# A first mixture of experts run on sorted tokens: seven tiles of 128 rows, each with one expert's weights

## The edit

Only one expert's output of a token is used, and the change computes only that one. After the gate, products with 0/1 matrices count each token's rank within its expert (`rank`), and VectorE works out a slot for each token, with each expert's tokens starting at a multiple of 128. That needs at most seven tiles of 128 slots. GpSimd scatters the 512 rows of `za` to HBM by four indirect DMAs of 128 rows, and SyncE loads the sorted rows back (`zs`). GpSimd gathers, for each tile, the up and down weights and biases of the tile's expert (128 rows of 1156 fp32 numbers) from HBM into one of three places (`wg`). TensorE transposes the seven tiles (`zsT`) and runs four up and four down products of 128x128 for each, in four items. The results are stored to HBM (`ys`), and four indirect DMAs gather them back in token order (`yg`) for the sum (`y0`). The weights of the first mixture are no longer loaded ahead, the masks are gone, and both scratch arrays are cleared ahead by SyncE (`unsorted`). The down products no longer use the accumulation bank. The string `TURNS` is another one, with a letter `w` for the weight gathers.

```diff
+HIDE = HID0 // E0
+SORTED = T // 128 + E0 - 1
+WEIGHTS_OF_EXPERT = 2 * HIDE + 128 + HIDE // 128
...
+PLACES_OF_EXPERTS = 3
...
-CHAIN += [("woT", 1), ("wo", 1), ("z2T",), ("gate0",), ("ohT",)]
-CHAIN += [("moe0", n) for n in range(HT // 2)] + [("woT", 0), ("wo", 0), ("y0",)]
+CHAIN += [("woT", 1), ("wo", 1), ("z2T",), ("gate0",), ("rank",), ("zs",), ("zsT",)]
+CHAIN += [("up", n) for n in range(4)] + [("woT", 0), ("wo", 0), ("yg",), ("y0",)]
 CHAIN += [(kind,) for kind in "ln1 xn1 hT gate1 hid met route logm vT qk2".split()]
 CHAIN += [("moe1", HT), ("glu", HT), ("topk",), ("v2",), ("combT",)]
 CHAIN += [(kind, n) for n in range(HT) for kind in ("moe1", "glu", "comb")] + [("y1",), ("woT", 2), ("wo", 2)]
-DOWN = [("down0", n) for n in range(HT // 2)] + [("down1", n) for n in (HT, *range(HT))]
-STREAMS = dict(c=CHAIN, d=DOWN, m=sum((max_items(u) + [("mrow", u)] for u in range(len(UNITS))), []),
+DOWN = [("down0", 0), ("down0", 1), ("ys", 0), ("down0", 2), ("down0", 3), ("ys", 1)]
+DOWN += [("down1", n) for n in (HT, *range(HT))]
+WEIGHT_READS = [("wg", n) for n in range(4)]
+STREAMS = dict(c=CHAIN, d=DOWN, w=WEIGHT_READS, m=sum((max_items(u) + [("mrow", u)] for u in range(len(UNITS))), []),
...
+def sorted_tiles(n):
+    return range(2 * n, min(2 * n + 2, SORTED))
+def gathered(item):
+    turn = GATHERS[item]
+    same = [i for i, n in GATHERS.items() if n % PLACES_OF_EXPERTS == turn % PLACES_OF_EXPERTS and n <= turn]
+    return turn % PLACES_OF_EXPERTS, 16 * sum(len(sorted_tiles(i[2])) for i in same)
...
+        self.z2s, self.zs, self.ysb, self.yt = (self.zaT, self.zbT), (self.rq, self.rk), (self.rq, self.zaT), self.zbT
+        self.hid0 = ((self.t2, za_flat), (tokens_flat(self.xn), self.rk))
...
+        wexp = sb("wexp", [128, PLACES_OF_EXPERTS, 2, WEIGHTS_OF_EXPERT])
...
-        MOE0 = [(gate0, m0_gate), (only, one_expert), (b2row, m0_b2), (up0, m0_up), (down0, m0_down)]
+        MOE0 = [(gate0, m0_gate), (tok_before, earlier_b), (tok_every, every_b)]
...
+                        for unsorted in zs:
+                            sp.dma_start(unsorted, zeros).then_inc(sem["unsorted"], 16)
...
+                elif kind == "zs":
+                    sp.wait_ge(e["scattered"], 16 * TT)
+                    for n, first, tiles in ((0, 0, TT), (1, TT, SORTED - TT)):
+                        sp.dma_start(m.zs[n][:, 0:tiles * 128].rearrange("p (k c) -> p k c", k=tiles),
+                                     zs[b][first * 128:(first + tiles) * 128].rearrange("(k p) c -> p k c", p=128))\
+                            .then_inc(e["sorted"], 16)
+                elif kind == "ys":
+                    n = item[2]
+                    freed(sp, ("down0", b, 2 * n), ("down0", b, 2 * n + 1))
+                    first, tiles = ((0, TT), (TT, SORTED - TT))[n]
+                    sp.dma_start(ys[b][first * 128:(first + tiles) * 128].rearrange("(k p) c -> p k c", p=128),
+                                 m.ysb[n][:, 0:tiles * 128].rearrange("p (k c) -> p k c", k=tiles))\
+                        .then_inc(e["y_stored"], 16)
...
-                elif kind == "ohT":
+                elif kind == "rank":
                     bank = claim_bank(item)
                     pe.wait_ge(e["onehot"], 1)
+                    flat = m.onehot[:].rearrange("p t e -> p (t e)")
+                    nc.tensor.matmul(bank[:, 0:TT * E0], tok_before[:], flat, start=True, stop=False)
+                    for away in range(1, TT):
+                        nc.tensor.matmul(bank[:, away * E0:TT * E0], tok_every[:], flat[:, 0:(TT - away) * E0],
+                                         start=False, stop=(away == TT - 1))
                     for t in range(TT):
-                        mm = nc.tensor.transpose(bank[0:64 + E0, t * 128:(t + 1) * 128], m.chosen[:, t, :], ident[:])
+                        mm = nc.tensor.matmul(bank[:, TT * E0:(TT + 1) * E0], tok_every[:], m.onehot[:, t, :],
+                                              start=(t == 0), stop=(t == TT - 1))
                     mm.then_inc(sem["full"], 1)
-                elif kind == "moe0":
-                    n = item[2]
-                    if n == 0:
-                        pe.wait_ge(sem["moe0_in"], 16 * len(MOE0))
-                        freed(pe, ("ohT", b))
+                elif kind == "zsT":
                     r = claim(item)
-                    expert = 2 * n // (HT // E0)
-                    for i in range(2):
-                        nc.tensor.matmul(PS[:, r + i, :], up0[:, 2 * n + i, :], m.z2T, start=True, stop=False)
-                    for i in range(2):
-                        mm = nc.tensor.matmul(PS[:, r + i, :], stack_of(only, i, 64)[:, expert, :],
-                                              stack_of(m.others, i, 64), start=False, stop=True)
+                    pe.wait_ge(e["sorted"], 32)
+                    for k in range(SORTED):
+                        mm = nc.tensor.transpose(PS[:, r + k // TT, (k % TT) * 128:(k % TT) * 128 + 128],
+                                                 sorted_part(m.zs, k), ident[:])
+                    mm.then_inc(sem["full"], 1)
+                elif kind == "up":
+                    r = claim(item)
+                    if item[2] == 0:
+                        freed(pe, ("zsT", b))
+                    place, landed = gathered(("wg",) + item[1:])
+                    pe.wait_ge(sem[f"expert{place}"], landed)
+                    for i, k in enumerate(sorted_tiles(item[2])):
+                        w = weights_of(item, i)
+                        for h in range(HIDE // 128):
+                            mm = nc.tensor.matmul(PS[:, r + i, h * 128:h * 128 + 128], w[:, h * 128:h * 128 + 128],
+                                                  sorted_part(m.z2s, k), start=True, stop=True)
                     mm.then_inc(sem["full"], 1)
                 elif kind == "down0":
                     n = item[2]
-                    if n == 0:
-                        claim_acc(item)
-                        freed(pe, ("ohT", b))
-                        nc.tensor.matmul(ACC, b2row[:], m.ohT, start=True, stop=False)
-                    freed(pe, ("moe0", b, n))
-                    for i in range(2):
-                        mm = nc.tensor.matmul(ACC, down0[:, 2 * n + i, :], m.hid0[n % 2][i],
-                                              start=False, stop=(2 * n + i == HT - 1))
-                    mm.then_inc(e["hid0_used"], 1)
-                elif kind in ("y0", "y1"):
-                    acc = ("down0", b, 0) if kind == "y0" else ("moe1", b, HT)
-                    pe.wait_ge(sem["acc_free"], ACCS[acc] + 1)
+                    bank = claim_bank(item)
+                    freed(pe, ("up", b, n))
+                    for i, k in enumerate(sorted_tiles(n)):
+                        w, hidden = weights_of(item, i), m.hid0[n % 2][i]
+                        for h in range(HIDE // 128):
+                            mm = nc.tensor.matmul(bank[:, i * 128:i * 128 + 128], hidden[:, h * 128:h * 128 + 128],
+                                                  w[:, HIDE + h * 128:HIDE + h * 128 + 128], start=(h == 0),
+                                                  stop=(h == HIDE // 128 - 1))
+                    mm.then_inc(sem["full"], 1)
...
-                elif kind == "moe0" and item[2] % 2 == 0:
+                elif kind == "zsT":
+                    r, free = full(item)
+                    act.activation(m.z2s[0], PS[:, r, :], ACT.Copy, scale=norm2).then_inc(free, 1)
+                    rest = (SORTED - TT) * 128
+                    act.activation(m.z2s[1][:, 0:rest], PS[:, r + 1, 0:rest], ACT.Copy, scale=norm2).then_inc(free, 1)
+                elif kind == "up":
                     n = item[2]
+                    r, free = full(item)
                     if n >= 2:
-                        act.wait_ge(e["hid0_used"], n - 1)
-                    r, free = full(item)
-                    for i in range(2):
-                        act.activation(m.hid0[n % 2][i], PS[:, r + i, :], ACT.Relu, bias=b1e[2 * n + i])\
-                            .then_inc(free, 1)
-                elif kind == "y0":
-                    act.wait_ge(e["hid0_used"], HT // 2)
-                    act.activation(m.t2, ACC, ACT.Copy).then_inc(sem["acc_free"], 1)
+                        act.wait_ge(sem["full"], FULL["down0", b, n - 2] + 1)
+                    elif n == 1:
+                        act.wait_ge(e["acc"], 2)
+                    w, hidden = weights_of(item, 0), m.hid0[n % 2][0]
+                    for h in range(HIDE // 128):
+                        last = act.activation(hidden[:, h * 128:h * 128 + 128], PS[:, r, h * 128:h * 128 + 128], ACT.Relu,
+                                              bias=w[:, 2 * HIDE + 128 + h:2 * HIDE + 129 + h])
+                    last.then_inc(free, 3 - len(sorted_tiles(n)))
...
-                    for place in (0, 64):
```

(147 more changed lines are left out.)

27 lines of the change are left out of this document (13 added, 14 removed).

## The program it belongs to

```python
def moe(x, gate_w, gate_b, W1, b1, W2, b2):      # W1: 4 x 512 x 128, W2: 4 x 128 x 512
    logits = x @ gate_w.T + gate_b
    top = jnp.argmax(logits, axis=-1)
    onehot = jax.nn.one_hot(top, N_EXPERTS, dtype=x.dtype)
    h = jax.nn.relu(jnp.einsum('btd,ehd->bteh', x, W1) + b1)
    y = jnp.einsum('bteh,edh->bted', h, W2) + b2
    return jnp.einsum('bted,bte->btd', y, onehot)
...
x = x + mla_attention(rmsnorm(x, norm1_w), ...)              # _L0_ffn_ref, causal, 16 heads
x = x + moe(rmsnorm(x, norm2_w), gate_w, gate_b, W1, b1, W2, b2)
...
xn = _layernorm(x)                                           # layer 0
x = x + _L0_attn_ref(xn, ...) + _L0_ffn_ref(xn, ...)         # two causal attentions and the mixture
xn = _layernorm(x)                                           # layer 1
x = x + _L1_attn_ref(xn, ...) + _L1_ffn_ref(xn, ...)         # full attention and a 32-expert mixture
```

## The kernel as it stood

| what | before |
|---|---|
| median of 3 runs | 490.72 us |
| profiled execution, span of its slowest core (core 4) | 486.6 us |
| spans of the eight cores | 480.4 to 486.7 us |
| TensorE (PE) busy | 432.9 us, 89% |
| VectorE (DVE) busy | 331.4 us, 68% |
| ScalarE (ACT) busy | 264.1 us, 54% |
| GpSimd (POOL) busy | 137.7 us, 28% |
| chain that ended last | PE 46%, ACT 6%, DVE 5%, issue 7% of the span |

### Profiler output for the unedited kernel

One profiled execution on the slowest core, in us unless ns is written; L12 is line 12 of the kernel. 1 busy time (PEld: TensorE's weight loads), 2 busy tenths in 40 slices (PEclk: granted clock), 3 DMA queues, 4 the chain that ended last, 5 costly groups with the idle time before them and its releaser, 6 DMA issues.

```text
span 486.6 us, 8482 instructions; the slowest of 8 cores (480.4 to 486.7 us)
## 1 busy us (share of the span) xinstructions
PE 432.9 (89%) x3082; PEld 185.9 (38%) x3082; DVE 331.4 (68%) x597; ACT 264.1 (54%) x386; POOL 137.7 (28%) x224
## 2 busy tenths in 40 slices
PE   6698868588989899999999979999999999989992
PEld 5355533333444543544444344334333323222121
DVE  3898598978787875663646367778778676676132
ACT  4653233267877775545254436412222787879972
POOL 4366550002243350200220423464343213030011
PEclk9976558879999999999999988999999999999998
DMA  7765529720503000000000451766152100000000
GB/s 197 265 195 165 163 84 289 265 68 3 121 15 67 4 1 1 2 3 0 0 1 0 134 127 57 200 205 150 34 170 84 64 4 1 2 1 2 2 22 22
DMA packets 30512, 38.81 MB, mean 80 GB/s; under 512 B 3516, under 2 KB 24896, under 8 KB 29568
## 3 DMA queue, kind: packets, MB, share of 16 engines
q1 hardware_dynamic: 29416, 37.76, 27.1%
q10 hardware_dynamic: 1056, 0.52, 0.4%
HBM read 27.98 MB, written 10.09 MB: 78 GB/s over the span
## 4 chain that ended last, share of the span: by engine, by line
PE 46%; issue 7%; ACT 6%; DVE 5%; POOL 3%; POOLq 0%; DVEq 0%; ACTq 0%
PE PS L623 7%; PE PS L743 5%; PE PS L819 5%; PE PS L808 4%; PE PS L756 4%; PE PS L597 4%; PE PS L809 4%; ACT probs L939 3%; PE PS L570 3%; PE PS L554 2%; DVE nmax L1124 2%; PE PS L710 1%; PE PS L549 1%; PE PS L777 1%; PE PS L745 1%
## 5 line engine op out<-in xcount | busy, mean ns | idle before, releaser
L1124 DVE TENSOR_REDUCE nmax<-PS 128x2 f32<-128x1024 f32 (+3 forms) x152 | 171.7, 1162 | 30.7 <-PE PS L584 16.6
L939 ACT ACTIVATE probs<-PS 128x1024 f32<-128x1024 f32 (+1 forms) x160 | 142.9, 940 | 56.0 <-DVE PS L1141 38.4
L570 PE MATMUL PS<-kst,qst 48*128 48x512 bf16 (+3 forms) x384 | 64.6, 356 | 14.6 <-ACT probs L939 7.6
L597 PE MATMUL PS<-qst,kst 50*128 50x512 bf16 (+3 forms) x384 | 55.9, 342 | 7.7 <-ACT probs L939 3.5
L623 PE MATMUL PS<-probs,vb 128*9 128x512 f32 (+3 forms) x512 | 55.2, 514 | 2.6 <-ACT probs L939 1.5
L1440 POOL TENSOR_SCALAR_AFFINE_SELECT probs<-probs 128x256 f32<-128x256 f32 x64 | 25.2, 407 | 83.3 <-ACT probs L939 82.7
L1141 DVE TENSOR_TENSOR PS<-PS,biasT 128x512 f32<-128x512 f32 x64 | 36.6, 623 | 11.7 <-PE PS L597 11.5
L1329 POOL TENSOR_TENSOR st<-st,const 128x4 f32<-128x4 f32 x34 | 23.6, 704 | 73.8 <-ACT zb L952 49.1
L570 PEld LDWEIGHTS PS<-kst,qst 48*128 48x128 bf16 x384 | 19.7, 98 | 54.8 <-issue 16.7
L597 PEld LDWEIGHTS PS<-qst,kst 50*128 50x128 bf16 x384 | 15.7, 95 | 57.5 <-ACT probs L939 19.9
L1457 POOL TENSOR_TENSOR t<-t,biasT 128x512 f32<-128x512 f32 x22 | 27.8, 1267 | 32.7 <-DVE t L1305 25.5
(11 more groups left out here) (256 smaller groups left out, 597.6 us busy)
## 6 DMA issues: line engine op xcount, KB each, us to landing
biasT<-scratch_weights SPq DMA_DIRECT2D x64, 128.0 KB, 3.4
qst<-scratch_parts SPq DMA_DIRECT2D x24, 192.0 KB, 3.5
kst<-scratch_parts SPq DMA_DIRECT2D x24, 192.0 KB, 4.5
biasT<-in_rel_t SPq DMA_DIRECT2D x2, 1024.0 KB, 11.4
scratch_parts<-q SPq DMA_DIRECT2D x5, 384.0 KB, 4.2
scratch_parts<-k SPq DMA_DIRECT2D x5, 384.0 KB, 2.5
scratch_parts<-q SPq DMA_DIRECT2D x5, 256.0 KB, 3.2
scratch_parts<-k SPq DMA_DIRECT2D x5, 256.0 KB, 2.3
```

Source lines behind the costliest of these rows:

```text
L570: mm = nc.tensor.matmul(PS[:, place + i, c - keys:c], stack_of(m.qst, i)[:, s, hl // 2, qt * 128:(qt + 1) * 128], stack_of(m.kst, i)[:, s, ...
L597: mm = nc.tensor.matmul(PS[:, ring + i, c:c + T - q0], stack_of(m.kst, i, ROWS + MAX_PARTS)[:, u % 2, hl // 2, kt * 128:(kt + 1) * 128], s ...
L939: act.activation(probs[:, n % 4, :, 0:w], PS[:, r:r + 2, 0:w], ACT.Exp, scale=1.0 if a == 0 else RSQ8).then_inc(free, 2)
L1124: dve.tensor_reduce(m.nmax[:, s, qt].rearrange("p (n i) -> p i n", i=2) [:, :, heads[0] // 2:heads[-1] // 2 + 1], PS[:, place:place + 2, 0 ...
```

## On the chip

New time over old: 1.0314, so slower.

The kernel after takes 505.34 us (503.41 to 507.45, 4 runs) against 490.25 us for the kernel before: a ratio of 1.0314, 95% interval 1.0276 to 1.0353. It is slower by 15 us where 27 us less were forecast. The profiled execution took 504.46 us.

What follows compares the result with a forecast made beforehand. The prediction took TensorE to bound the first mixture (busy 115.0 of 120 us). From 490.7 us it took 40 us of net TensorE work and added 12 us for the new chain: 463 us, 8 times in 10 between 446 and 488.

Steps and rivals of the forecast that it cites:

- The step that failed: First mixture, 165 to 285 us: TensorE is the limit, so a microsecond of products removed shortens the span if other work is ready.
- The sum of about 40 us net: TensorE in the first mixture: some 75 us removed, against 31 us of products, 2 of transposes and about 1 of ranks added.
- 31 were forecast: New up and down products of the sorted tiles: 224 records, at 3.3 us for 24, are 31 us of TensorE.
- The charge for the new chain: Sorted mixture: 12 us for uncovered waits and attention work with less TensorE work to hide behind; four HBM passages total 18 us.
- the weight gathers would fall where the DMA engines are idle: Expert weight gathers, 8.3 MB in all, fall where the DMA engines are nearly idle, 0.00 to 0.26 busy.
- scores and values of both batches: The new item order puts this work beside the new chain's waits, so most of them are covered.
- The strongest way to the other side: Each indirect DMA holds GpSimd 4.5 us, ten per batch 45 us; 55 us uncovered gives 506 us. Slower by over 0.2%: 0.12.
- the forecast took 4.5 for either: Each of the rows' four passages through HBM (scatter, load, store, gather) takes about 4.5 us, 18 us together.

## Afterwards

### Why the prediction was wrong

**The main cause.** The products that the change removed had been filling TensorE's waits and holding its clock, so taking them away shortened almost nothing, and the new traffic through HBM was then paid on top. With the rows kept on the core and the weights fixed, but all else of the change in place, the kernel took 488.6 us against 490.8 for the kernel before: of 37 us of TensorE work removed, 2 us came back as time. In the same kernel with the item order of the kernel before, which is the cleanest comparison, it was 3 us (486.7 against 490.0): work fell by 36 us, TensorE's idle time rose by 22 and its loss to the half clock by 10. The scatter, sorted load, store, gather and weight gathers then added 16.7 us, to 505.3 us. Of that traffic's cost a part falls on one die alone: the four cores of die 0 had a median span of 499.0 us and those of die 1 487.9, against 482.7 and 482.0 without the traffic. Three cores of die 0 have the freezes of the last section, 14.3 us in all on the slowest; what these alone cost was not taken apart.

**What bounds the stretch.** The step that failed was that a microsecond of products taken away between 165 and 285 us shortens the span, because TensorE was busy there for 115.0 of 120 us. The busy share told that TensorE was the limit with those products in place. It did not tell how much shorter the chains behind it were. In the kernel with no new traffic and the new order, TensorE idles almost only in steps that did not change: it waits 3.5 us for the scaled rows of the second norm, twice about 3 us for the normalised rows of layer 1 and 3.0 to 3.8 us for a stack load. Median idle time of a core rose by 17 us (56 to 73), all of it between 165 and 300 us. In the old order it rose by 22 us, and some 12 us of the idle time there are short waits at the new mixture's own steps (its down products wait for ScalarE and VectorE). From the choice of the experts to the mixture's sum, batch 0 took 57.4 us before and 54.6 in this kernel, batch 1 75.5 and 69.8 (medians over the cores): the stretch kept most of its length. Yet the work is not free there. With each new product done twice in the kernel without traffic, 25 us more of work cost 15.7 us of time (504.3 against 488.6). Why 25 us added cost so much more than 37 us removed gave was not settled.

**The clock.** The forecast had no term for it. Before, the granted clock was 1.00 in all three windows from 165 to 285 us. After, it was 0.93, 0.76 and 0.85 on the slowest core; products at half clock cost 40 us instead of 21 over the span. Not all of that belongs to the removed products: about 6 of these 19 us lie ahead of 165 us, before the mixture, where the new order differs as well (the loss there is 17 us before, 24 after, and 18 with the old order and no traffic). That this is a cost and not only a way to fill waits was shown by putting idle products into three waits of the kernel with neither kind of traffic: it went from 488.6 to 480.6 us. The Trainium skill, "TensorE: Matmul & The Clock Gate", "Part 1: The HAM clock gate", says that the clock follows how busy TensorE has been recently; by that rule, the windows here agree: they fall from 1.00 to 0.76 as its busy time falls from 39.7 of 40 us to 30.3 of 40.

**The work removed.** The sum of about 40 us net was right in size: 36 us in the median core. The new products took 34.5 us where 31 were forecast, part of it the clock.

**The charge for the new chain.** 12 us were charged for four passages through HBM and fifteen indirect DMAs per batch; it measured 16.7 us. Keeping the rows on the core saves 15.0 us (505.3 against 490.3), fixed weights save 7.7 (497.7), so the two overlap. That the weight gathers would fall where the DMA engines are idle and cost nothing did not hold. Of the rise of 25 us in TensorE's idle time 17 come without any traffic, so scores and values of both batches left 8 us of the new waits uncovered there. The span of the median core rose by 9 us with the traffic (from 482 to 492), and the slowest core's distance from it from 4 to 11 us.

**The strongest way to the other side.** It named 506 us, and 505.3 came, but by another mechanism: that the numbers agree is luck. It had each indirect DMA hold GpSimd for 4.5 us. The rows say 0.95 to 0.99 us. The groups of GpSimd in the kernel after (us busy, mean ns, then idle time and what ended it):

```profile
L1531 POOL DMA_INDIRECT wexp<-in_m_experts,experts x14 | 13.9, 991 | 13.6 <-DVE rq L1311 9.3 <-issue 2.4 <-DVE experts L1294 1.3
L1522 POOL DMA_INDIRECT scratch_sorted<-za,slots x8 | 7.9, 987 | 14.5 <-DVE experts L1294 12.6 <-issue 1.9
L1538 POOL DMA_INDIRECT zbT<-scratch_mixed,slots x8 | 7.6, 954 | 25.6 <-DMA scratch_mixed<-zaT 24.0 <-issue 1.6
```

The last row is not a price of the gathers either: GpSimd waited 24.0 us in two waits that ended when the stored results had landed, but the last store of a batch was issued only 2.3 us (batch 0) and 7.5 us (batch 1) before these waits ended; the rest was waiting for the down products. The profile's medians are 6.9 and 7.2 us for the landing of these stores and 2.8 and 3.1 for the loads of the sorted rows, where the forecast took 4.5 for either. A row of an indirect DMA ends long before its data are there: on core 1 the last of six weight gathers ends on GpSimd at 198.2 us, and the DMA engines, with almost nothing but these weights to move, are still 0.76 busy from 201 to 206 us. The Trainium skill, "Perfetto Trace Analysis", "DMA Instruction — SWDGE (GPSIMD)", says the same of this form: the profiler's end is when the descriptors are written, not when the data have moved. The trace agrees, by the time from 198.2 to 206 us. The last gather of batch 0's results ends at 246.5 us on core 1, and the sum that needs them starts at 253.4; between them lie 5.4 us of a freeze, so this gap tells nothing of the landing.

**The order.** The other order was not the cause: run in the old one, the kernel without the traffic took 486.7 us against 488.6 in the new one.

### What to carry to other kernels

A busy share near 100% says that an engine is the limit with its present work, not that the stretch shrinks with it; ask which chain comes next and how long it is without the work, since large products between other items may be what covers their latency. Price the removal with the clock in it: a TensorE that starts to wait also runs slower, and a few idle products in the longest waits gave back 8 us here. A sort through HBM adds passages in a row, here of 2 to 7 us each; put other work beside each of them that is not already covering something else.

### What the hardware showed that was not expected

On cores 0, 1 and 3 of the kernel after, TensorE, VectorE and ScalarE come to a near stop together. The timeline of TensorE on core 1 (start us, length, then the idle time before it):

```profile
195.82 0.25 PE L642 MATMUL PS<-identb,biasR 64*128 64x64 bf16 x5
196.93 0.19 PE L642 MATMUL PS<-identb,biasR 64*128 64x64 bf16 x1 [0.86 <-issue]
197.67 0.19 PE L642 MATMUL PS<-identb,biasR 64*128 64x64 bf16 x1 [0.55 <-issue]
198.41 0.19 PE L642 MATMUL PS<-identb,biasR 64*128 64x64 bf16 x1 [0.56 <-issue]
```

and that of VectorE:

```profile
200.70 0.69 DVE L1245 TENSOR_TENSOR xn<-xn,PS 128x512 f32<-128x512 f32 x1 [5.26 <-remote]
...
224.91 0.49 DVE L1311 TENSOR_TENSOR rq<-PS,wexp 128x128 f32<-128x128 f32 x2 [3.63 <-remote]
```

Products that wait for nothing are issued one in 0.74 us, where core 4 runs eight of them in 0.28 us, and VectorE starts at 200.70 on a result that TensorE had finished at 194.57. Core 1 has freezes of 5.3, 3.6 and 5.4 us, core 4 none, and their spans are 502.7 and 487.2 us. In all three GpSimd goes on issuing indirect DMAs. The DMA engines of the core are 0.99, 0.13 and 0.63 busy in them, so full DMA engines are not what they share. Freezes show only in the two kernels with indirect scatter and gather of rows; the kernels with indirect weight gathers alone, or with the rows moved by plain DMAs, have none. What holds the engines was not settled, nor why one die has them in one kernel and the other die in another. A run that takes the row DMAs apart from the rest on one core was not made.
